# One order per engine, a two-bank PSUM ring and a three-place score stack in an attention and expert block

### Which function is being tuned?

```python
# x: (8, 512, 128); 16 heads of 8; all float32
q, k = rope(heads(x @ Wq)), rope(heads(x @ Wk))
v = heads(x @ Wv)
attn = softmax(where(causal, q @ k.T / sqrt(8), -inf))
x = layernorm(x + (attn @ v) @ Wo)
logits = x @ router_w.T + experts_bias            # 8 experts
rw, sel = top_k(logits, 2); rw = softmax(rw)
moe = sum over the 2 of rw * (silu(x @ w1[e]) * (x @ w3[e])) @ w2[e]
shared = (silu(x @ sw1) * (x @ sw3)) @ sw2
out = layernorm(x + moe + shared)
```

### What does the change do?

Each engine gets its own order: every part has a place `AT[...]` and, on some engines, a shift `LATER`. The banks PV and XY become a ring of two, `R` and `R + 1`, that all their uses take in turn. The stack has three places of half a stage in place of two, the two sides of a slot load in one transfer, and the first stage's rope parts go from GpSimd to VectorE. `probs` has 16 places in place of 20, `xT` two in place of one, `yg` one in place of two.

```diff
-MAX_AT = [(24.28, 36.36, 37.18), (7.0, 16.32, 16.98)]
-T_BEFORE, TANH_AFTER, GLU_AFTER, DOWN_AFTER, STORE_AFTER = 1.4, 0.4, 0.8, 1.5, 2.0
+AT = dict(values=2.4, v=9.59, stack1=-16.11, max1=-14.31, max1_end=2.4, rows1=6.87, maxima1=5.93, heads_T0=3.94,
+          heads_T1=5.1, out_T=7.62, out=8.05, ln1_stats=8.5, ln1=9.6, x1_T=10.52, router=11.12, weights=12.22,
+          load_residual=-10.57, load_x=-17.32, x_T=-15.54, project0=-14.05, project1=-13.87, rope=-12.34, rest=-6.92,
+          low=-2.85, store_parts=2.39, stack0=3.62, max0=7.73, max0_end=23.51, rows0=32.09, maxima0=36.26,
+          count=12.37, rank=12.66, scatter=13.87, scatter_step=0.5, shared=11.71, shared_step=2.73, routed=27.99,
+          margin=0.99, apart=0.95, T=-1.8, tanh=0.07, glu=0.79, down=1.89, stored=4.0, rows_ahead=7.14,
+          weight_ahead=8.77, weight_late=0.46, gather=5.77, gather_step=1.36, combine=1.88)
+LATER = {("act", "out"): -0.34, ("act", "rest"): 3.12, ("act", "rope"): 3.27, ("act", "scores"): 0.13, ("act",
+         "values"): 0.16, ("act", "weights"): -0.16, ("act", "x_T"): -0.19, ("dve", "count"): -0.16, ("dve",
+         "max"): 0.43, ("dve", "max_rows"): -0.5, ("dve", "project"): 0.58, ("dve", "rank"): 0.63, ("dve",
+         "router"): 0.52, ("pool", "ln1"): -0.38, ("pool", "ln2"): -0.5, ("pool", "low"): 0.24, ("pool",
+         "rest"): -0.5, ("pool", "rope"): -0.27, ("pool", "scores"): 0.46, ("pool", "shared_rows"): 1.1}
...
-    PRING = 2 * UPG
+    PRING = 16
+    PLACES = 3
...
-        for at, kind, n in NEXT:
-            add(now - NB + at, kind, s, n)
...
+        now, over, ahead = NB * s, NB * s + NB, NB * s - NB
+        for kind in ("load_x", "x_T", "rope", "rest", "low", "store_parts"):
+            add(ahead + AT[kind], kind, s, 0)
+        for half, first in enumerate((ahead, now)):
+            begin, end = AT[f"max{half}"], AT[f"max{half}_end"]
...
+            add(first + AT[f"stack{half}"], "stack", s, half)
...
-    order = [(kind, key) for _, _, kind, key in sorted(events) if kind != "step"]
+    def line(engine):
+        return [(kind, key) for _, _, kind, key in
+                sorted((at + LATER.get((engine, kind), 0), n, kind, key) for at, n, kind, key in events if kind != "step")]
+    RING = ("x_T", "v", "values", "max_rows", "out_T", "out", "x1_T", "router", "count", "rank", "T", "down")
+    for kind, key in line("pe"):
+        if kind in RING:
+            ring_use[(kind, *key)] = len(ring_use)
...
-        stack = sb("stack", [KM, 2, H, S], BF16)
+        stack = sb("stack", [KM, PLACES, 2, HH, S], BF16)
...
-        SC, M, PV, GU, XY = 0, 2, 4, 5, 7
+        SC, M, GU, R = 0, 2, 4, 6
+        def bank(*use):
+            return R + ring_use[use] % 2
...
-        STACK = 16 * 2 * len(SLOTS)
+        STACK = 16 * len(SLOTS)
...
             def stack_parts(s, half):
+                n = 2 * s + half
                 sp.wait_ge(scr_out, s * 16 + 16)
-                if s > 0:
-                    sp.wait_ge(st_ps, (s - 1) * NB + (half + 1) * NB // 2)
+                if n >= PLACES:
+                    sp.wait_ge(st_ps, (n - PLACES + 1) * (NB // 2))
...
-                for k, pair in enumerate(SLOTS):
-                    for c, part in enumerate(pair):
-                        sp.dma_start(stack[DK * k:DK * k + DK, c, half * HH:(half + 1) * HH, :],
-                                     scratch[part, c].rearrange("(d h) n -> d h n", h=H)[:, half * HH:(half + 1) * HH, :])\
-                          .then_inc(stacked[half], 16)
+                for k, (qa, kb) in enumerate(SLOTS):
+                    both_sides = bass.AP(scratch.tensor, scratch[0, qa, half * HH, 0].offset,
+                                         [[H * S, DK], [(3 + kb - qa) * P * S, 2], [1, HH * S]])
+                    sp.dma_start(stack[DK * k:DK * k + DK, n % PLACES, :, :, :].rearrange("d c h n -> d c (h n)"),
+                                 both_sides).then_inc(stacked[n % PLACES], 16)
...
-            def xy_bank_free(use):
-                if xy_use[use] > 0:
-                    pe.wait_ge(xy_free, xy_use[use])
+            def ring_bank_free(*use):
+                if ring_use[use] >= 2:
+                    pe.wait_ge(free(*use), ring_use[use] // 2)
```

More of the change, by code:

```diff
@@ L111, in build_block @@
[L111 to L117, removed]
+            add(now + AT["values"] + UPG * (g + 1), "values", s, g)
+        for pair in range(2):
+            add(over + AT[f"heads_T{pair}"], "heads_T", s, pair)
+            add(ahead + AT[f"project{pair}"], "project", s, pair)
@@ new lines, in build_block @@
+        for kind in ("out_T", "out", "ln1_stats", "ln1", "x1_T", "router", "weights", "load_residual"):
+            add(over + AT[kind], kind, s, 0)
+        for kind in ("load_x", "x_T", "rope", "rest", "low", "store_parts"):
+            add(ahead + AT[kind], kind, s, 0)
+        add(now + AT["v"], "v", s, 0)
+        for half, first in enumerate((ahead, now)):
+            begin, end = AT[f"max{half}"], AT[f"max{half}_end"]
+            for k in range(NAH):
+                add(first + begin + (end - begin) * k / (NAH - 1), "max", s, NAH * half + k)
+            add(first + AT[f"rows{half}"], "max_rows", s, half)
+            add(first + AT[f"stack{half}"], "stack", s, half)
+            add(first + AT[f"maxima{half}"], "maxima", s, half)
@@ L118, in build_block @@
         for t in range(T):
[L119 to L123, removed]
+            add(over + AT["shared"] + AT["shared_step"] * t, "step", "shared", s, t)
+    begins = [NB * members[-1] + NB + AT["routed"] for members in SORTED]
+    begins.append(begins[-1] + TILES[-1] * AT["apart"] + AT["margin"])
     for g, members in enumerate(SORTED):
[L125 to L133, removed]
+        over = NB * members[-1] + NB
+        add(over + AT["count"], "count", g)
+        add(over + AT["rank"], "rank", g)
+        tiles = [(s, t, r) for s in members for t in range(T) for r in range(2)]
+        for n, (s, t, r) in enumerate(tiles):
+            add(over + AT["scatter"] + AT["scatter_step"] * n, "scatter", g, s, t, r)
+        step = (begins[g + 1] - begins[g] - AT["margin"]) / TILES[g]
@@ L141, in build_block @@
             add(at, "step", "routed", g, k)
[L142 to L155, removed]
+            add(max(at - step * (WRING - 1) + AT["weight_late"], over + AT["rank"] + 0.5 + 0.01 * k), "weight", g, k)
@@ L158, in build_block @@
+        for n, (s, t, r) in enumerate(tiles):
+            add(at + AT["gather"] + AT["gather_step"] * n, "gather", g, s, t, r)
+        for n, s in enumerate(members):
+            end = at + AT["gather"] + AT["gather_step"] * 2 * T * (n + 1) + AT["combine"]
+            for k, kind in enumerate(("combine", "ln2_stats", "ln2", "out_rows")):
+                add(end + k, kind, s)
     steps, last_at = [], None
@@ L187, in build_block @@
                 m_use[(kind, *key, n)] = len(m_use)
-        if kind in ("router", "count", "rank", "T", "down"):
-            xy_use[(kind, *key)] = len(xy_use)
+        if kind == "T":
+            routed_use[key] = len(routed_use)
+    for kind, key in line("sp"):
         if kind == "weight":
@@ L198, in build_block @@
             shared_use[i] = len(shared_use)
+    reads = [(kind, *key, n) if kind != "max" else (kind, *key) for kind, key in line("dve")
+             if kind in ("project", "max", "heads_T") for n in range(1 if kind == "max" else 2)]
+    assert reads == list(m_use)
     weight_step = [step_of[("routed", *key)] for key in weight_use]
@@ L287, in build_block, with full, free, filled @@
         y_sb_done = sem("y_sb_done"); out_done = sem("out_done")
+        def bank(*use):
+            return R + ring_use[use] % 2
+        def full(*use):
+            return ring_full[ring_use[use] % 2]
+        def free(*use):
+            return ring_free[ring_use[use] % 2]
+        def filled(*use):
+            return full(*use), ring_use[use] // 2 + 1
+        def drained(*use):
+            return free(*use), ring_use[use] // 2 + 1
         block = ctx.enter_context(nc.Block())
-        STACK = 16 * 2 * len(SLOTS)
+        STACK = 16 * len(SLOTS)
         FIRST_LOADS = 6
@@ L299, in stores_of, with rope_sum, split_rest, split_low @@
             return sum(1 for i, key in enumerate(routed_key) if i % YRING == n and key[0] <= g)
+        def rope_sum(eng, s):
+            eng.wait_ge(m_free, max(m_use[("project", s, c, 1)] for c in range(2)) + 1)
+            eng.tensor_tensor(qk[:, :, :], qk[:, :, :], rest[:, :, :], ALU.add).then_inc(qk_sb, 1)
+        def split_rest(eng, s):
+            eng.wait_ge(part0, s + 1)
+            eng.tensor_tensor(rest[:, :, :], qk[:, :, :], parts[:, :, 0, :], ALU.subtract).then_inc(rest_done, 1)
+        def split_low(eng, s):
+            eng.wait_ge(part1, s + 1)
+            eng.tensor_tensor(parts[:, :, 2, :], rest[:, :, :], parts[:, :, 1, :], ALU.subtract).then_inc(part2, 1)
         @block.sync
@@ L355, in load_weight @@
                 if use >= WRING:
```

(106 more changed lines are left out.)

251 lines of the change are left out of this document (105 added, 146 removed).

### Where does the old version spend its time?

How to read it: one execution, slowest core, us unless ns; L and a number is a source line. 1 busy time by engine, 2 the same in 40 slices (tenths; PEclk the granted TensorE clock), 3 DMA queues, 4 the chain that set the end, 5 groups by cost and what they waited for, 6 DMA issues and landing times.

```text
span 1063.3 us, 14494 instructions
## 1 busy us (share of the span) xinstructions
PE 723.3 (68%) x4715; PEld 476.9 (45%) x4715; DVE 479.6 (45%) x1289; ACT 336.1 (32%) x770; POOL 336.7 (32%) x530
## 2 busy tenths in 40 slices
PE   2267768576868686868776686868776796557660
PEld 1022335333634464446544464446554574436550
DVE  5145417344634563346345563346354572433252
ACT  1014323342334343433323243433333344211230
POOL 6004113222551231123763231123762142603203
PEclk9558877888778888888867888888887899786795
DMA  1641130220164325331534324431454434422471
GB/s 45 119 118 41 21 51 30 31 40 11 46 146 94 69 79 103 89 68 55 115 114 91 68 85 97 92 64 55 112 155 128 121 92 132 123 93 73 130 200 37
DMA packets 77736, 91.36 MB, mean 86 GB/s; under 512 B 10464, under 2 KB 61024, under 8 KB 76128
## 3 DMA queue, kind: packets, MB, share of 16 engines
q1 hardware_dynamic: 73568, 82.07, 31.7%
q0 software_dynamic: 4096, 8.40, 2.7%
HBM read 67.95 MB, written 22.09 MB: 85 GB/s over the span
## 4 chain that ended last, share of the span: by engine, by line
PE 39%; DVE 16%; DMA 16%; issue 10%; SPq 7%; POOL 6%; ACT 3%; another core or an unknown queue 2%; POOLq 0%; ACTq 0%; DVEq 0%
PE ps L787 9%; DMA stack<-parts_scratch 7%; DMA x_t<-in_x 6%; PE ps L799 6%; DVE negmax L867 5%; PE ps L661 5%; SPq L329 4%; PE ps L693 4%; PE ps L639 3%; PE ps L679 3%; PE ps L657 3%; DVE gate L994 2%; DVE hid L1002 2%; POOL yg L471 2%
## 5 line engine op out<-in xcount | busy, mean ns | idle before, releaser
L867 DVE TENSOR_REDUCE negmax<-ps 128x1 f32<-128x384 f32 (+3 forms) x352 | 216.6, 639 | 198.7 <-PE ps L661 185.1
L437 POOL TENSOR_SCALAR_AFFINE_SELECT probs<-probs 128x256 f32<-128x256 f32 (+1 forms) x320 | 117.5, 368 | 555.0 <-ACT probs L513 552.3
L513 ACT ACTIVATE probs<-ps 128x512 f32<-128x512 f32 x320 | 188.1, 597 | 205.2 <-PE ps L679 194.7
L657 PE MATMUL ps<-mask_bf,ident_bf 128*128 128x128 bf16 (+2 forms) x352 | 99.4, 282 | 95.5 <-DMA stack<-parts_scratch 67.2
L679 PE MATMUL ps<-stack 99*128 99x384 bf16 (+3 forms) x512 | 139.0, 346 | 23.0 <-DMA stack<-mparts 20.7
L661 PE MATMUL ps<-stack 96*128 96x512 bf16 (+3 forms) x512 | 149.0, 353 | 0.0
L994 DVE SCALAR_TENSOR_TENSOR gate<-th,ps 128x256 f32<-128x256 f32 x131 | 54.4, 416 | 170.3 <-ACT th L569 148.1
L799 PE MATMUL ps<-w_tile,hid 128*128 128x128 f32 x396 | 76.6, 321 | 79.8 <-DVE hid L1002 63.4
L787 PE MATMUL ps<-xgT,w_tile 128*128 128x128 f32 x792 | 128.2, 314 | 1.9 <-ACT y_routed L582 1.1
L787 PEld LDWEIGHTS ps<-xgT,w_tile 128*128 128x128 f32 x792 | 120.4, 228 | 10.0 <-issue 3.8
L799 PEld LDWEIGHTS ps<-w_tile,hid 128*128 128x128 f32 x396 | 58.9, 212 | 105.2 <-DVE hid L1002 84.9
(11 more groups left out here) (110 smaller groups left out, 760.8 us busy)
## 6 DMA issues: line engine op xcount, KB each, us to landing
w_tile<-in_experts SPq DMA_DIRECT2D x99, 384.0 KB
stack<-parts_scratch SPq DMA_DIRECT2D x192, 64.0 KB
rows_out<-y_routed SPq DMA_DIRECT2D x99, 64.0 KB
parts_scratch<-parts SPq DMA_DIRECT2D x8, 768.0 KB, 3.7
xg<-rows_in SPq DMA_DIRECT2D x21, 256.0 KB, 4.2
rows_in<-zeros SPq DMA_DIRECT2D x2, 1472.0 KB, 25.0
x_t<-in_x SPq DMA_DIRECT2D x8, 256.0 KB, 10.5
x_r<-in_x SPq DMA_DIRECT2D x8, 256.0 KB, 3.9
```

The source lines that it names most:

```text
L437: pool.affine_select(out=area, in_=area, compare_op=ALU.is_ge, fill=0.0, base=0, pattern=pattern, channel_multiplier=-1).then_inc(masked, 1)
L513: act.activation(probs[:, v % PRING, :], ps[:, SC + v % 2, :], ACT.Exp, scale=SCALE).then_inc(exp_done, 1)
L657: pe.matmul(diagonal, ident_bf[:, :], mask_bf[:, :].rearrange("p (o s) -> p o s", o=1).broadcast_to([P, n, P]), start=True, stop=False, sk ...
L867: dve.tensor_reduce(negmax[:, h0:h0 + n, i], unit[:, :, 0:(i + 1) * P], AX_X, ALU.max, negate=True).then_inc(m_free, 1)
```

### What were the times without the change?

| | |
|---|---|
| three runs, median | 1071.34 us (1062.02 to 1074.42) |
| profiled execution | 1065.31 us, its span 1063.3 us |
| granted TensorE clock, mean | 0.808 |
| TensorE busy | 723.3 us, 68% of the span |
| VectorE busy | 479.6 us, 45% |
| GpSimd, ScalarE busy | 336.7 us, 336.1 us, 32% each |
| moved by DMA | 91.36 MB, 85 GB/s to and from memory |

### What was predicted before the run?

The prediction took the order of TensorE's own queue to bound the six middle stages. Savings of 57 us (transfers), 8 us (second ring bank) and 19 us (down products), together 84 us, gave 987 us, range 940 to 1050 us.

### Faster or slower?

New time over old: 0.8045, so faster.

The kernel takes 860.41 us (median of ten runs, 855.77 to 867.16) against 1071.45 us before: a ratio of 0.8045, 95% interval 0.8012 to 0.8077. It is 211 us faster, and lies 80 us under the range of the prediction.

A forecast was written before the change was run, and what follows sets the result against it.

The forecast's parts named there:

- TensorE's busy time: Middle stages: TensorE busy 501.86 of 680 us at a granted clock of 0.83; no saving in it was forecast.
- the waits for transfers: Middle stages: waits for stack (33.0 us), input rows (25.1) and maxima (8.8), together 66.9 us, to shrink by 57 us.
- the sum: Middle stages: 57 us from transfers, 8 from the second ring bank, 19 from down products, together 84 us.
- TensorE's in-order queue: Six middle stages, 190 to 870 us: TensorE's queue order bounds the kernel; the rest is waits at its head.
- this hint, 6 us a stage: Second stack half's load, 5 us ahead of its first maximum: some 6 us a stage can stay, only partly counted.
- The second ring bank: Row transposes waiting 10.9 us for the drain of one bank: 8 us of this should go.
- Down products behind their gates: Down products waiting 37.7 us for gated rows: moving them later should free about half, 19 us.
- Head and tail: Start and end of the kernel: TensorE waits there on chains that the change hardly shortens; no gain counted.
- The rival: Expert transposes and down products sharing banks with attention: 131 steps wait 1.0 us each, about 1100 us; slower had chance 0.07.

The follow-up runs named there:

- ScalarE's two: The kernel after with two shifts at zero, ScalarE's first two copies of the split parts standing 3.27 and 3.12 units earlier: 880.03 us, ratio 0.822.

### Why was the prediction wrong?

The prediction forecast 987 us, 84 us less than before, with 940 to 1050 us as the range. The kernel took 860.4 us, 211 us less. The direction was right, the size was not.

The main cause of the gain is the new places of the work in the engines' orders. With all the new resources (two-bank ring, three half places, merged transfers) but the old places and one common order, the kernel took 1023.8 us: the resources alone give 47 us, the places on top of them 163. No single group of places carries that. Put back alone, the loads and projections with the maxima cost 101 us, the experts' places 76 us, the shifts between engines 89 us, and the ring taken apart (attention on one bank, routing and experts on the other) 52 us. That is 318 us together for 211, so these gains are not independent.

Three steps of the prediction failed. Its sum put the change of TensorE's busy time at nothing, and that fell by 94.7 us, most of it because products ran at the higher of two clock levels. It let the waits for transfers shrink by 57 us; they shrank by 15.5. And it left the tail as it was, which became 30 us shorter from the last score to the end. The first two are seen in the six stages from the first score of the second stage to the first score of the last, here before and after (from, to, us; busy us of PE, PEld, DVE, ACT and POOL with instructions; clock, DMA share, GB/s):

```profile
137.90:814.60 676.70, 497.60 (x3266) 325.73 (x3267) 323.69 (x866) 234.57 (x514) 225.24 (x372) 0.81 0.34 79
141.00:659.60 518.60, 413.44 (x3253) 289.70 (x3252) 306.62 (x824) 227.35 (x512) 208.89 (x363) 0.90 0.41 100
```

They take 158.1 us less: 84.2 us of TensorE's busy time and 73.9 us of its idle time. Ahead of them the kernel takes 3.1 us more, behind them 56.8 us less. Their idle time by what ended it, us:

| TensorE waits for | before | after |
|---|---|---|
| transfers: stack halves, input rows, maxima | 75.3 | 59.8 |
| a bank's drain, at a row transpose | 10.9 | 0 |
| the gated rows `hid`, at a routed down product | 32.1 | 12.4 |
| all else | 60.8 | 33.0 |
| together | 179.1 | 105.2 |

So 73.9 us of idle time went, close to the 84 us of the sum, but that is luck: the transfers gave 41.5 us less than forecast, and 27.8 us came from waits that the sum did not name.

Point by point:

- *TensorE's in-order queue bounds the middle stages, by waits at its head.* This held. Over the span its idle time fell from 340.0 to 222.9 us, and no other engine's busy time moved by more than 7 us.

- *The waits for transfers, 66.9 us in the middle stages, shrink by 57 us.* This failed. The waits for input rows and maxima did go (29.6 and 12.7 us in the six stages, none after), but the wait for a stack half, half of the sum, rose from 33.0 to 59.8 us. The places of the maxima had moved forward with the loads: the second half's load stands 1.8 units (of 40 to a stage) ahead of its first maximum and needs 12 us. The prediction had this hint, 6 us a stage, which is 36 us in six stages, but its 57 us left only 9.9 us standing. The first half's load is late as well: in the chain of waits it is issued at 395.19 us, as soon as the store of its parts has landed, and TensorE stands 7.38 us for it. With the maxima alone put back to their old, later places no wait for a stack half was left but that at the start of the kernel; TensorE then waited 47.6 us for the maxima and 29.5 us for their transfer, and the kernel took 853.4 us, no less within its interval. With the loads, projections, splits and stack loads put back too it took 961.3 us, 108 us more. In the traces, whose spans lie 109.5 us apart, 78 us of this are idle time, 70 of them at waits for input rows and stack halves, and 31 us are busy time. So the early places of the loads were worth more than the waits named in the sum.

- *The second ring bank takes 8 us from the drain of one bank.* The wait that was priced, 10.9 us, did go. But the ring is worth more in the new order than that row could show: with the two banks apart the kernel took 912.8 us, 52 us more. A down product then waits 31.8 us, in 41 waits, for the copy of another tile's transpose, and the attention's products wait 20.1 us for the rows of maxima; before, a down product had 19 waits of the first kind, 10.0 us together.

- *Down products behind their gates, 19 us.* In the six stages the wait for `hid` fell by 19.7 us, so the row was read rightly; but the experts' places as a whole were worth 76 us.

- *What was not in the sum: TensorE's busy time.* The sum took its 501.86 us in the middle as fixed and only cut waits. Over the span the same 4715 products took 94.7 us less, 45% of the fall, at a mean granted clock of 0.875 in place of 0.808, where 1.0 is 2.4 GHz and 0.5 is 1.2 GHz. The traces put most of this on the clock. At each level a product takes nearly as long after as before (605 and 604 ns at the upper, 1061 and 1062 ns at the lower, for the values products of 512 columns); but 1114 products ran wholly at the lower level before, and 484 after. While the clock stood at the upper level TensorE was busy 126 ns a product before, at the lower 232 ns, so by an estimate the 673 products that moved up (those that ran across a change counted half to each level) are worth 71 of the 95 us. The rest is that products follow each other more closely: at the upper level it is 119 ns a product after. Over nine kernels with these products the busy time falls nearly as that count does, from 723.3 us at 1114 to 624.3 us at 412. What raised the clock is not shown. The Trainium skill, "TensorE: Matmul & The Clock Gate", Part 1 (The HAM clock gate), says that the array's clock is gated by how busy TensorE has lately been. The two kernels agree with this, with a clock of 0.91 where TensorE was busy 81% of the middle and 0.83 where it was 74%. That is a correlation, and not a strict one: with the maxima alone put back the idle time was as after (224.3 and 222.9 us) at a clock of 0.902, and with all shifts at zero it was less than with the loads and projections put back (271.7 and 302.4 us) at a lower clock (0.831 and 0.853). Filling waits of the kernel before with 168 throwaway products made it 7 us faster (ratio 0.989 to 0.997) but left the busy time of its own products at 725.6 us against 723.3. That less idling raised the clock is thus not shown.

- *Head and tail stay as they are.* This failed for the tail: the first scores came 10.5 us later (70.4 to 80.9 us), but from the last score to the end it took 112 us in place of 142.

- *The rival, that each of 131 expert steps waits 1.0 us behind attention's uses of the shared banks, 131 us.* It did not come: in the middle the down products waited 1.7 us for the drain of a bank, 0.3 us of it for the attention's, and the row transposes not at all.

What stays open: what raises the clock; the third half place and the merged transfers by themselves; and which of the eighteen remaining shifts carry the 69 us that ScalarE's two do not (with those two at zero it was 880.0 us, with all at zero 949.0 us).

### What carries over to other kernels?

Where one in-order queue bounds a kernel, the wait that ends last in each stage is not the price of moving work: take one wait away and another takes its place (the stack's for the maxima's). Here the waits named in the sum gave 46 us of the 84 promised, and the rest of the 211 us came from places that it left out: other waits, TensorE's busy time and the tail. Give each engine its own place for work that waits on a slower partner (putting all onto one order again cost 89 us), and ask for a load before a burst on the same queue, not behind it. When a change cuts TensorE's idle time by a third, read its busy time and granted clock too: here busy time was 95 of 212 us, most of it (71 us by the estimate above) from products that ran at the upper clock level, though no run shows that the smaller idle time by itself brought the higher clock.

### What did the runs show of the hardware?

- Merging twelve transfers of 64 KB into six of 128 KB did not make a half of 768 KB land sooner: 10.71 and 11.31 us before, 12.07 and 12.49 us after, counted from the last issue. Only the issue is halved (4.09 to 2.01 us).
- A load of 256 KB that was issued behind such a burst landed after 11.74 us; the first of its kind, at the start of the kernel, took 2.8 us.
- The granted clock stood at one of two levels. A values product with 512 columns in float32 took 605 ns at the upper (1.0) and 1061 ns at the lower (0.5), in the kernel before.
- Throwaway bf16 products of 512 columns, twelve at a time in waits of some 5 us, took 380 ns each; the mean granted clock was 0.815 with them and 0.808 without, and 1149 and 1114 of the kernel's own 4715 products ran wholly at the lower level.
